# LSTM weights prepared beside a batch-norm layer, a layer's output added to X between the next layer's first convolutions, and the first LSTM pass run stream by stream

## The chip, the cores and the metric

The kernel runs on one NeuronCore of one Trainium2 chip. The metric is the device time of one execution in microseconds (us). The core has five engines that run side by side, each through its own list of instructions: TensorE (PE, matrix products and transposes), VectorE (DVE), ScalarE (ACT), GpSimd (POOL) and SyncE (SP, which issues the DMAs here). They meet only at semaphores. SBUF is the on-chip memory; PE writes into eight PSUM banks, called `bank_a[0..3]` and `bank_b[0..3]` here.

## The reference, cut to what matters

Four graph layers stand one behind another, each applied to a normalised copy of X and added to X; X is 16 batches x 512 nodes x 128 features, fp32. The change concerns the end of the third layer (two linear maps with batch norms) and the fourth (two convolutions, then four LSTM passes over windows of 1, 2, 3 and 4 nodes, each writing into the last node of its window).

```python
h = relu(layernorm(x))
x = x + _L2_gnn_ref(h, adj, W1, b1, g1, be1, W2, b2, g2, be2)
    #   agg = A_hat @ h;  z = relu(batchnorm(agg @ W1.T + b1));  batchnorm(z @ W2.T + b2)
h = relu(layernorm(x))
x = x + _L3_gnn_ref(h, adj, Wg0, bg0, Wg1, bg1, Wih, Whh, bih, bhh)

def _L3_gnn_ref(x, adj, ...):
    h = relu(einsum('ts,bsh->bth', adj, x @ Wg0 + bg0))
    h = relu(einsum('ts,bsh->bth', adj, h @ Wg1 + bg1))
    for p in range(1, MAX_SKIP + 1):              # 1, 2, 3, 4
        nw = Tv // p
        wins = h[:, :nw * p, :].reshape(Bv * nw, p, Hd)
        last = _lstm_last(Wih[p-1], Whh[p-1], bih[p-1], bhh[p-1], wins)
        h = h.at[:, arange(nw) * p + (p - 1), :].set(last.reshape(Bv, nw, Hd))
    return h
```

## The kernel before

Every fp32 matrix is kept as a sum of two parts, hi and lo, and a product is three matmuls (`split_matmul`: hi with hi, lo with hi, hi with lo). A product into PSUM is thus mostly followed by one copy on ACT (hi) and one subtraction on DVE (lo). The 16 batches go in 8 pairs. Each engine's program is written out by hand in the order in which it runs; nothing reorders it. Programs are cut into blocks (`nc.Block`), and at the end of a block all engines wait for each other. Line numbers are those of the profile.

`phase_b` has two blocks. The first convolves by pairs, multiplies with W1 and takes statistics. The second is the **batch-norm layer**: ACT (L1267) and DVE (L1296, L1298: two of four ring places of the second half) normalise, PE multiplies with W2 in whole fp32 (L1253, four products a batch `j`), ACT copies the product out with its bias (L1271), DVE takes statistics (L1303). PE and DVE run loops (`Fori`) there.

`phase_c` begins with a **preparation block**, L1373 on. SP loads the LSTM weights (`lstm_raw`) and small parameters. ACT applies the second batch norm batch by batch into `y_norm` (L1419), PE transposes it (L1400, four 128x128 blocks a batch), DVE adds the result to X (L1435). Then the seven weight matrices f = 0..6 are transposed by PE (L1407), copied by ACT (L1425) and subtracted by DVE (L1446), and the bias products (L1411) and their splits follow.

The **main block** runs the fourth layer in 4 turns (`GROUPS`) of two *streams*, s0 and s1, one pair each; s0 owns `bank_a`, s1 `bank_b`. Its head clears padding on DVE (`clear_pads`, L1853 to L1856), takes layer-norm statistics of the first pairs (POOL raises to -1/2), normalises and splits. The **first convolutions** of the two pairs are four sets of 12 matmuls, after which DVE writes the lo part of the sum (`s_agg_lo`, L1796; it raises the semaphore `drained`). `by_rows` multiplies with Wg0 (L1671, L42 to L44), and a turn begins with the second convolution (`conv_h1`) and `by_features`.

Then the **recurrence**: per stream 11 units n = 0..10, which are p=1 for batch 0 and 1 (n = 0, 1), p=2 steps 0 and 1 (n = 2, 3), p=3 (n = 4..6), p=4 (n = 7..10). A unit is: PE gate products (`lstm_step`), ACT gates (L1592, three or four), DVE cell (`s_c`, L1812 or L1821), ACT tanh (L1598), DVE output in three operations (`s_h_hi` L1839, `Y` L1841 which raises `has_h`, `s_h_lo` L1843). The gates of the next unit *of the same stream* wait for `has_h`. `ORDER` sets which unit follows which: n outside, streams inside, so the streams alternate. In between PE fills the next turn's first convolutions into the bank of the forget gate, which is free at that point (`FILL`, (stream, n) to batch); the unit behind it waits at its FORGET gate for `drained`.

`keep_warm` issues matmuls of 128 columns whose result nobody reads. The lines that set these orders:

```python
FILL = {(0, 2): 0, (0, 4): 1, (1, 4): 0, (1, 7): 1}
ORDER = [(s, n) for n in range(UN) for s in streams]
if ahead and g == FORGET and (s.number, n - 1) in FILL:
    pe.wait_ge(s.drained, 4 * (u + 1) + FILL[s.number, n - 1] + 1)
keep_warm(pe, bank_a[0], ident, 40)
```

Of the kernel before, what the change touches and what calls it, by code (L numbers as in the profile page):

```python
# [12 lines left out]
P = 128  # L13
# [50 lines left out]
def build(nc, x, adj, alpha, w, d, fc_w, fc_b, l1_w, l1_blin, l1_b, w1, b1, g1, be1, w2, b2, g2, be2,  # L64
# [13 lines left out]
    with top:  # L78
# [21 lines left out]
        with ExitStack() as middle:  # L100
# [983 lines left out]
def phase_b(nc, sb, sb_split, sem, passed, bank_a, bank_b, X, ident, pow_half, ah_t, Y2, bn2, ln2, layer2,  # L1084
            B, N, D, KT, PAIRS, HID):
# [3 lines left out]
    with ctx:  # L1089
# [7 lines left out]


        with ExitStack() as tmp:
# [22 lines left out]
            with nc.Block() as block:  # L1122

                @block.tensor
                def _(pe):
                    def conv(i, s):
# [24 lines left out]
                    product(PAIRS - 1)  # L1151

                @block.scalar
                def _(act):
# [22 lines left out]
                    for s in range(2):  # L1177
                        turn(PAIRS - 2 + s, s, False)

# [49 lines left out]
        with ExitStack() as tmp:  # L1229
# [3 lines left out]
            w2_full = sb(tmp, "w2_full", [P, HID, D])  # L1233
            has_w2, z_by_act, z_shifted, z_by_dve = sem("has_w2"), sem("z_by_act"), sem("z_shifted"), sem("z_by_dve")
# [7 lines left out]
            with nc.Block() as block:  # L1242
                @block.tensor
                def _(pe):
# [12 lines left out]
                    for s in range(RING):  # L1257
                        product(0, s, True)
                    with pe.Fori(1, B // RING) as t:
                        for s in range(RING):  # L1260
                            product(t, s, False)

# [29 lines left out]
                def _(dve):  # L1292
                    def norm(t, s):
                        y = hidden(RING * t + s, 1)
# [10 lines left out]

                    dve.tensor_tensor(w2_full[:, :, :], as_f32(w2_t.hi), as_f32(w2_t.lo), ALU.add).then_inc(has_w2, 1)
                    for s in BY_DVE:
                        norm(0, s)
                    with dve.Fori(1, B // RING) as t:
# [13 lines left out]
def phase_c(nc, sb, sb_split, sem, passed, bank_a, bank_b, X, ident, pow_half, at, Y2, bn2, rows_sum,  # L1323
# [639 lines left out]
```

## Time and profile before

| | |
|---|---|
| device time, median of 3 runs | 1171.6 us (1171.39 to 1174.71) |
| the profiled execution: its time | 1170.99 us |
| the profiled execution: its span | 1169.2 us |
| busy: PE / DVE / ACT / POOL | 1056.3 / 847.3 / 590.9 / 82.8 us |
| batch-norm layer's second block | 654.4 to 690.2 |
| preparation block | 690.2 to 712.7 |
| head of the main block, to the first `conv_h1` | 712.7 to 744.9 |
| four turns, to the end | 744.9 to 1169.2 |

The span goes from the first to the last instruction; the time has 1.8 us more. A row of the timeline gives start and length of one instruction, or of a run of like ones (`x4`), and in brackets how long the engine had stood idle and what ended that. Matmuls overlap, so the distance between two starts, not the length of a row, is what one costs. PEclk is the granted clock as a share of full speed: 1.00 stands for 2.4 GHz, 0.50 for 1.2 GHz.

### The profile page before, as it was taken

What the parts mean: (1) busy time and instruction counts of PE and PEld (TensorE: products, weight loads), DVE (VectorE), ACT (ScalarE), POOL (GpSimd) and SP (SyncE); (2) the same over time, 40 slices, a digit from 0 to 9 for tenths busy, and PEclk for the clock granted to TensorE, in tenths of its full rate; (3) what the DMA queues carried; (4) which work ended last, traced back from release to release, by engine and by line L of the source; (5) the groups of instructions that cost most, each with busy time, mean ns of one, the idle gap of its engine ahead of it and who ended that gap; (6) DMA issues with size and microseconds to landing.
All of it is one profiled execution on the core that took longest, in us unless ns stands there. A gap on an engine that the chain in (4) does not pass through costs nothing. (4 is left out here: it accounts for less than half of the span.)

```text
span 1169.2 us, 16762 instructions
## 1 busy us (share of the span) xinstructions
PE 1056.3 (90%) x5437; PEld 874.1 (75%) x5437; DVE 847.3 (72%) x2104; ACT 590.9 (51%) x1160; POOL 82.8 (7%) x90
## 2 busy tenths in 40 slices
PE   5899999999999999995899777989998999999986
PEld 5777878787877777784688346869886887798786
DVE  6735777676767777578896668667787785776777
ACT  2323445353535352434354772387747755763764
POOL 0002020202020110102000001100010000000000
PEclk9999999999999999998899898999999999999998
DMA  7000000000000000000000030000010001001001
GB/s 189 10 1 1 1 0 0 0 0 0 0 0 0 0 0 0 0 1 0 1 1 0 1 72 1 1 1 1 1 37 1 1 1 36 1 1 37 0 1 36
DMA packets 27556, 12.74 MB, mean 11 GB/s; under 512 B 7152, under 2 KB 26480, under 8 KB 27504
## 3 DMA queue, kind: packets, MB, share of 16 engines
q1 hardware_dynamic: 27504, 12.09, 4.1%
q8 instruction: 28, 0.46, 0.2%
q14 instruction: 24, 0.20, 0.1%
HBM read 7.89 MB, written 4.19 MB: 10 GB/s over the span
## 5 line engine op out<-in xcount | busy, mean ns | idle before, releaser
L868 DVE TENSOR_TENSOR Y<-bank_a,Y 128x512 f32<-128x512 f32 x48 | 33.1, 689 | 87.8 <-PE bank_a L44 87.8
L1598 ACT ACTIVATE Y<-s_c 128x512 f32<-128x512 f32 (+2 forms) x88 | 45.5, 517 | 80.5 <-DVE s_c L1821 51.9
L741 ACT ACTIVATE Y<-Y,neg_max 128x512 f32<-128x512 f32 x64 | 46.1, 721 | 78.5 <-DVE neg_max L909 76.4
L1592 ACT ACTIVATE Y<-bank_a,gate_bias 128x512 f32<-128x512 f32 (+2 forms) x156 | 76.3, 564 | 10.4 <-PE bank_a L1705 9.7
L1592 ACT ACTIVATE Y<-bank_b,gate_bias 128x512 f32<-128x512 f32 (+2 forms) x156 | 75.6, 562 | 8.3 <-PE bank_b L1705 8.1
L165 POOL TENSOR_TENSOR ln_rstd<-ln_var,pow_half 128x8 f32<-128x8 f32 (+1 forms) x24 | 39.4, 1640 | 504.2 <-DVE ln_var L159 504.2
L173 ACT ACTIVATE Y<-X,ln_shift,ln_rstd 128x128 f32 (+1 forms) x128 | 51.0, 482 | 34.9 <-POOL ln_shift L167 34.9
L1839 DVE TENSOR_TENSOR s_h_hi<-Y 128x512 fp32r<-128x512 f32 (+2 forms) x64 | 35.2, 550 | 37.3 <-ACT Y L1598 37.3
L572 PE MATMUL bank_b<-ident,Y 128*128 128x128 f32 x320 | 46.0, 280 | 14.4 <-ACT Y L741 7.2
L572 PE MATMUL bank_a<-ident,Y 128*128 128x128 f32 x384 | 53.6, 275 | 5.8 <-ACT Y L173 2.5
L42 PE MATMUL bank_a<-x_t_hi,R_hi 128*128 128x512 f32 x144 | 57.1, 397 | 0.0
L44 PE MATMUL bank_a<-x_t_hi,R_lo 128*128 128x512 f32 x144 | 56.9, 395 | 0.0
L43 PE MATMUL bank_a<-x_t_lo,R_hi 128*128 128x512 f32 x144 | 56.9, 395 | 0.0
L729 ACT ACTIVATE probs_t_hi<-bank_b 128x512 fp32r<-128x512 f32 x48 | 27.0, 600 | 56.8 <-PE bank_b L572 56.8
L572 PEld LDWEIGHTS bank_b<-ident,Y 128*128 128x128 f32 x320 | 37.6, 143 | 20.6 <-DVE Y L929 10.3
L572 PEld LDWEIGHTS bank_a<-ident,Y 128*128 128x128 f32 x384 | 44.3, 141 | 10.6 <-issue 3.0
L717 ACT ACTIVATE x_t_hi<-bank_a 128x512 fp32r<-128x512 f32 x48 | 26.2, 596 | 51.0 <-PE bank_a L572 42.3
L42 PE MATMUL bank_a<-at_hi,g_rows_hi 128*128 128x512 f32 x128 | 50.9, 398 | 0.0
L44 PE MATMUL bank_a<-at_hi,g_rows_lo 128*128 128x512 f32 x128 | 50.7, 396 | 0.0
L43 PE MATMUL bank_a<-at_lo,g_rows_hi 128*128 128x512 f32 x128 | 50.6, 395 | 0.0
L1841 DVE TENSOR_TENSOR Y<-Y 128x258 f32<-128x258 f32 (+3 forms) x88 | 48.3, 549 | 3.0
L909 DVE CUSTOM_DVE_ANT_0 Y<-Y 128x512 f32<-128x512 f32 x64 | 42.7, 686 | 0.0
(408 smaller groups left out, 3244.4 us busy)
## 6 DMA issues: line engine op xcount, KB each, us to landing
X<-in_x_dram SPq DMA_DIRECT2D x16, 256.0 KB, 4.4
out_dram<-X SPq DMA_DIRECT2D x16, 256.0 KB, 2.6
adj_rows<-in_adj_dram SPq DMA_DIRECT2D x1, 1024.0 KB, 6.0
lstm_raw<-in_L_gnn_Whh_dram SPq DMA_DIRECT2D x1, 768.0 KB, 7.9
w_raw<-in_L_gnn_W_dram SPq DMA_DIRECT2D x2, 128.0 KB, 2.2
wg_raw<-in_L_gnn_Wg_dram SPq DMA_DIRECT2D x2, 64.0 KB, 5.2
bg_raw<-in_L_gnn_bg_dram SPq DMA_DIRECT2D x2, 64.0 KB, 3.9
w_raw<-in_L_gnn_w_dram SPq DMA_DIRECT2D x1, 64.0 KB, 5.2
```

The costliest lines, as they stand in the source:

```text
L42: pe.matmul(out, w.hi, x.hi, start=start, stop=False, skip_group_check=shared)
L43: pe.matmul(out, w.hi, x.lo, start=False, stop=False, skip_group_check=shared)
L44: return pe.matmul(out, w.lo, x.hi, start=False, stop=stop, skip_group_check=shared)
L165: pool.tensor_tensor(rstd, self.var[:, :], pow_half[:, :], ALU.pow).then_inc(self.has_rstd, 1)
L173: last = act.activation(self.rows[:, k, b, :], self.tile(X, pair, k, b), ACT.Identity, bias=self.of_tile(self.shift, n, t), scale=self.of_ ...
L572: last = pe.transpose(bank[:, k * P:(k + 1) * P], tile, ident[:, :])
L741: act.activation(probs[:, nt, :], scores[:, nt, :], ACT.Exp, bias=neg_max[:, b, nt:nt + 1], scale=-1.0, accum_out=row_sum[:, b, nt:nt + 1] ...
L909: dve.tensor_tensor_reduce(scores[:, nt, :], scores[:, nt, :], probs[:, nt, :], -1.0, 3.0e38, ALU.add, ALU.min, neg_max[:, b, nt:nt + 1]). ...
L1592: act.activation(dst, src, ACT.Tanh if g == CELL else ACT.Sigmoid, bias=gate_bias[:, p - 1, g:g + 1]).then_inc(s.gates_read, 1)
L1598: act.activation(dst, src, ACT.Tanh).then_inc(s.has_tc, 1)
L1839: dve.tensor_tensor(hi, tc_w, o_w, ALU.mult).then_inc(s.h_hi, 1)
L1841: dve.tensor_tensor(tc, tc, o, ALU.mult).then_inc(s.has_h, 1)
```

## The change

- **LSTM weights.** Both big DMAs are issued at the start of the first block of `phase_b`, into batches of `Y2` that this block has no use for. PE transposes all seven matrices behind its last product there, into seven banks; ACT copies six of the hi parts behind its own last work. The subtractions, the seventh copy and all work on `wg`, `bias` and `gate_bias` go to DVE in the batch-norm block, one piece a step (`extra`), and the four bias products to PE behind the product of batch 8. Both loops are written out there. The 12 small DMAs are issued at the start of that block.
- **Preparation block.** It is gone, and with it one meeting of all engines. ACT normalises y in place (batches 0 to 9, then s0's split, 10 and 11, s1's split, 12 to 15). PE's transposes go into two banks in turn (`Y_BANKS`), DVE's adds (`x2`) follow them, and both lie between the statistics, the splits and the first convolutions.
- **Padding** is cleared by POOL; the part that lies in y's place after the second pair's scales.
- **First pass.** `ORDER` runs units 0 and 1 of s0, then of s1, then alternates. `FILL` is moved and may name the other stream. In the last turn, which has nothing to fill, 10 warm-up matmuls stand at each of the four places; in the head 24 stand for 40.

```diff
+            with ExitStack() as late:
+                l3 = dict(wih_t=ah_t, whh_t=m1[:, 0:SKIP - 1, :], ...
...
+                def lstm_weights():
+                        pe.wait_ge(raw_in, 2 * 16)
+                        for f in range(W):
+                            if f >= 3:
+                                pe.wait_ge(y_read, Y * (PAIRS - 1) + f - 3 + 1)
+                            for g in range(GATES):
+                                last = pe.transpose(W_BANKS[f][:, g * P:(g + 1) * P], raw[:, f, g, :], ident[:, :])
...
                     product(PAIRS - 1)
+                    lstm_weights()
...
+                    for f in range(BY_ACT):
+                        act.wait_ge(s_filled, f + 1)
+                        act.activation(weights(f).hi, W_BANKS[f][:, :], ACT.Copy).then_inc(s_hi, 1)
...
-                    with pe.Fori(1, B // RING) as t:
+                    for t in range(1, B // RING):
                         for s in range(RING):
                             product(t, s, False)
+                            if (t, s) == (2, 0):
+                                pe.wait_ge(has_diag_rows, 1)
+                                pe.wait_ge(s_lo, W)
+                                for k in range(KT):
+                                    last = pe.matmul(bank_b[0][:, k * P:(k + 1) * P], bg_raw[:, 1, :], diag_rows[:, k, :],
...
                             product_stats(RING * (t - 1) + s)
+                            extra(RING * (t - 1) + s)
...
-    FILL = {(0, 2): 0, (0, 4): 1, (1, 4): 0, (1, 7): 1}
+    FILL = {(1, 2): (1, 0), (0, 4): (0, 0), (1, 4): (1, 1), (0, 7): (0, 1)}
+    WARM = 10
...
+        Y_BANKS = [bank_a[0], bank_b[0]]
+        Y_HEAD = 5
...
-        ORDER = [(s, n) for n in range(UN) for s in streams]
+        FIRST_PASS = 2
+        ORDER = [(s, n) for s in streams for n in range(FIRST_PASS)] + [(s, n) for n in range(FIRST_PASS, UN) for s in streams]
+        drained_before = {(of, n + 1): b for (_, n), (of, b) in FILL.items()}
...
+                norm_y(range(0, 10))
+                split_input(streams[0], 0)
+                norm_y(range(10, 12))
+                split_input(streams[1], 0)
+                norm_y(range(12, B))
...
+                def by_features(s, u):
+                    if u == 0:
+                        pe.wait_ge(x2_done, B)
...
+                    if ahead:
+                        conv_input(s, u + 1, b)
+                    else:
+                        keep_warm(pe, bank_of(s, AGG_0), ident, WARM)
...
-                keep_warm(pe, bank_a[0], ident, 40)
+                y_transposes(range(0, Y_HEAD))
+                keep_warm(pe, bank_a[3], ident, 24)
+                conv_input(s0, 0, 0)
+                y_transposes(range(5, 7))
+                conv_input(s1, 0, 0)
...
+                by_rows(s0, 0)
+                y_transposes(range(13, 14))
+                by_rows(s1, 0)
+                y_transposes(range(14, B))
```

What the new order does is seen at three places. First DVE at the start of the fourth layer. Before, when the preparation block is over (`s_h_hi`, `s_h_lo`, `Y` are the cleared paddings, `s_ln_*` the layer-norm statistics):

```order
720 L1853 MEMSET s_h_hi 128x2x2
721 L1854 MEMSET s_h_lo 128x2x2
722 L1855 MEMSET Y 128x516
723 L1856 MEMSET Y 128x516
724 L1853 MEMSET s_h_hi 128x2x2
725 L1854 MEMSET s_h_lo 128x2x2
726 L1855 MEMSET Y 128x516
727 L1856 MEMSET Y 128x516
728 L150 BN_STATS s_ln_stats<-X 128x6 [waits s0_has_pads,s1_has_pads]
729 L150 BN_STATS s_ln_stats<-X 128x6 x7
730 L155 BN_AGGR s_ln_mv<-s_ln_stats 128x2 [waits s0_ln3_has_stats]
```

Now (`X<-bank` is the add of one batch, which waits for PE's transposes, `yt_filled`):

```order
713 L1952 TENSOR_TENSOR X<-bank_a,X 128x4x128 [waits yt_filled]
714 L1952 TENSOR_TENSOR X<-bank_b,X 128x4x128 [waits yt_filled]
715 L1952 TENSOR_TENSOR X<-bank_a,X 128x4x128 [waits yt_filled]
716 L1952 TENSOR_TENSOR X<-bank_b,X 128x4x128 [waits yt_filled]
717 L154 BN_STATS s_ln_stats<-X 128x6 [waits x2_done]
718 L154 BN_STATS s_ln_stats<-X 128x6 x7
719 L159 BN_AGGR s_ln_mv<-s_ln_stats 128x2 [waits s0_ln3_has_stats]
720 L159 BN_AGGR s_ln_mv<-s_ln_stats 128x2 x7
721 L162 TENSOR_SCALAR s_ln_neg_mean<-s_ln_mv 128x8 [waits s0_ln3_has_mv]
722 L163 TENSOR_SCALAR s_ln_var<-s_ln_mv 128x8
723 L1952 TENSOR_TENSOR X<-bank_a,X 128x4x128 [waits yt_filled]
724 L154 BN_STATS s_ln_stats<-X 128x6 [waits x2_done]
```

The paddings are gone from DVE, four adds stand ahead of the statistics of s0, and one between those and the statistics of s1.

Second, PE at the same place. Before, from the bias products that end the preparation (`s_f` is the split input of the first convolution):

```order
931 L1411 MATMUL bank_b<-diag_rows,bg_raw 128x128 [waits has_diag_rows]
932 L1411 MATMUL bank_b<-diag_rows,bg_raw 128x128 x3
933 L1373 UNCONDITIONAL_BRANCH
934 L1657 UNCONDITIONAL_BRANCH [waits barrier_Pool_Activation_PE_DVE_SP_release]
935 L50 MATMUL bank_a<-ident 128x128 x40
936 L42 MATMUL bank_a<-at_hi,s_f_hi 128x512 [waits s0_f_lo]
937 L43 MATMUL bank_a<-at_lo,s_f_hi 128x512
938 L44 MATMUL bank_a<-at_hi,s_f_lo 128x512
```

Now (`Y` is the normalised y, transposed for DVE's adds):

```order
922 L1811 MATMUL bank_b<-ident,Y 128x128 [waits x2_done,has_y]
923 L1811 MATMUL bank_b<-ident,Y 128x128 x3
924 L1811 MATMUL bank_a<-ident,Y 128x128 [waits x2_done,has_y]
925 L1811 MATMUL bank_a<-ident,Y 128x128 x3
926 L50 MATMUL bank_a<-ident 128x128 x24
927 L42 MATMUL bank_a<-at_hi,s_f_hi 128x512 [waits s0_f_lo]
```

The transposes wait for the add two batches back (`x2_done`), since there are two banks; no work on weights is left ahead of the first convolution.

Third, ACT at the first LSTM pass of a turn: gates (`Y<-bank,gate_bias`) and tanh (`Y<-s_c`). Before:

```order
297 L1592 ACTIVATE Y<-bank_a,gate_bias 128x512 [waits s0_relu_lo]
298 L1592 ACTIVATE Y<-bank_a,gate_bias 128x512 [waits s0_gates_full] x2
299 L1598 ACTIVATE Y<-s_c 128x512 [waits s0_has_c]
300 L1592 ACTIVATE Y<-bank_b,gate_bias 128x512 [waits s1_gates_full,s1_relu_lo]
301 L1592 ACTIVATE Y<-bank_b,gate_bias 128x512 [waits s1_gates_full] x2
302 L1598 ACTIVATE Y<-s_c 128x512 [waits s1_has_c]
303 L1592 ACTIVATE Y<-bank_a,gate_bias 128x512 [waits s0_gates_full,s0_has_h]
304 L1592 ACTIVATE Y<-bank_a,gate_bias 128x512 [waits s0_gates_full] x2
305 L1598 ACTIVATE Y<-s_c 128x512 [waits s0_has_c]
306 L1592 ACTIVATE Y<-bank_b,gate_bias 128x512 [waits s1_gates_full,s1_has_h]
307 L1592 ACTIVATE Y<-bank_b,gate_bias 128x512 [waits s1_gates_full] x2
308 L1598 ACTIVATE Y<-s_c 128x512 [waits s1_has_c]
```

Now:

```order
283 L1596 ACTIVATE Y<-bank_a,gate_bias 128x512 [waits s0_has_pads]
284 L1596 ACTIVATE Y<-bank_a,gate_bias 128x512 [waits s0_gates_full] x2
285 L1602 ACTIVATE Y<-s_c 128x512 [waits s0_has_c]
286 L1596 ACTIVATE Y<-bank_a,gate_bias 128x512 [waits s0_gates_full,s0_has_h]
287 L1596 ACTIVATE Y<-bank_a,gate_bias 128x512 [waits s0_gates_full] x2
288 L1602 ACTIVATE Y<-s_c 128x512 [waits s0_has_c]
289 L1596 ACTIVATE Y<-bank_b,gate_bias 128x512 [waits s1_gates_full,s1_relu_lo]
290 L1596 ACTIVATE Y<-bank_b,gate_bias 128x512 [waits s1_gates_full] x2
291 L1602 ACTIVATE Y<-s_c 128x512 [waits s1_has_c]
292 L1596 ACTIVATE Y<-bank_b,gate_bias 128x512 [waits s1_gates_full,s1_has_h]
293 L1596 ACTIVATE Y<-bank_b,gate_bias 128x512 [waits s1_gates_full] x2
294 L1602 ACTIVATE Y<-s_c 128x512 [waits s1_has_c]
```

The second unit of s0 (the second group on `bank_a`) now follows directly on the first, and its gates wait for the `has_h` of that unit.

## Rows read from the trace of the kernel before

**Rows 1.** Windows: start:end, length; busy by engine; clock; DMA share; GB/s.
```profile
654.40:690.20 35.80, 29.66 (x64) 12.87 (x64) 19.33 (x38) 27.29 (x40) 0.55 (x1) 0.92 0.00 1
690.20:712.70 22.50, 15.76 (x101) 12.23 (x101) 19.52 (x37) 16.01 (x24) 0.00 (x0) 0.89 0.45 94
712.70:745.10 32.40, 30.40 (x185) 27.53 (x186) 23.22 (x105) 6.26 (x9) 7.47 (x8) 0.92 0.01 1
...
963.40:1065.60 102.20, 98.75 (x570) 87.18 (x567) 76.42 (x135) 62.04 (x120) 0.00 (x0) 1.00 0.04 11
1065.60:1169.20 103.60, 85.53 (x464) 75.03 (x462) 75.22 (x133) 57.26 (x112) 0.00 (x0) 0.91 0.07 21
```

**Rows 2.** Timeline of DVE, preparation: start, length, instruction, idle before.
```profile
692.36 0.69 DVE L1435 TENSOR_TENSOR X<-bank_b,X 128x512 f32 x1 [2.68 <-PE bank_b L1400]
...
703.51 0.41 DVE L1437 TENSOR_TENSOR wg_lo<-wg_raw,wg_hi 128x256 fp32r<-128x256 f32 x1
...
712.70 0.06 DVE L1853 MEMSET s_h_hi<- 128x4 f32 x1 [0.33 <-PEq L1373]
...
714.52 0.49 DVE L1856 MEMSET Y<- 128x516 f32 x1
```

**Rows 3.** Groups by shape, preparation: busy time, mean ns; idle before, releaser.
```profile
L1435 DVE TENSOR_TENSOR X<-bank_b,X 128x512 f32 x16 | 10.8, 690 | 3.1 <-PE bank_b L1400 3.0
...
L1407 PE MATMUL bank_a<-ident,lstm_raw 128*128 128x128 f32 x28 | 3.8, 280 | 1.5 <-DVE wih_t_lo L1446 1.2 <-DMA bhh_col<-in_L_gnn_bhh_dram 0.3
...
L1411 PE MATMUL bank_b<-diag_rows,bg_raw 128*128 128x128 f32 x8 | 1.1, 275 | 0.0
```

**Rows 4.** Timeline of PE, the products of the batch-norm layer (W2).
```profile
656.08 4.33 PE L1253 MATMUL bank_a<-Y,w_full 128*128 128x512 f32 x5 [6.16 <-ACT Y L1267]
...
659.63 26.11 PE L1253 MATMUL bank_a<-Y,w_full 128*128 128x512 f32 x60
```

**Rows 5.** Groups by shape, DVE's statistics in the batch-norm block.
```profile
L1303 DVE BATCH_NORM_STATS2 stats<-Y x12 | 8.3, 694 | 10.7 <-ACT Y L1271 10.7
```

**Rows 6.** Windows around idle stretches of PE (columns as in rows 1).
```profile
656.10:660.10 4.00, 4.00 (x5) 1.80 (x6) 0.57 (x2) 2.09 (x4) 0.00 (x0) 0.51 0.00 0
...
763.00:765.10 2.10, 0.05 (x1) 0.05 (x1) 1.93 (x3) 2.08 (x5) 1.37 (x2) 1.00 0.00 0
765.90:769.30 3.40, 3.40 (x10) 2.64 (x9) 1.78 (x3) 3.21 (x6) 0.00 (x0) 0.51 0.00 0
```

**Rows 7.** Timeline of PE, head: fourth convolution, products by rows, second convolution.
```profile
735.03 0.39 PE L42 MATMUL bank_b<-at_hi,s_f_hi 128*128 128x512 f32 x1
...
737.78 0.39 PE L1671 MATMUL bank_a<-bias_hi,ones_diag 128*128 128x512 f32 x1
...
744.93 0.45 PE L42 MATMUL bank_a<-at_hi,s_h_hi 128*128 128x512 f32 x1
```

**Rows 8.** Timeline of ACT, third turn of the recurrence.
```profile
982.19 0.63 ACT L1598 ACTIVATE Y<-s_c 128x512 f32<-128x512 f32 x1
...
985.63 0.63 ACT L1598 ACTIVATE Y<-s_c 128x512 f32<-128x512 f32 x1 [1.08 <-DVE s_c L1812]
...
1002.81 2.43 ACT L1592 ACTIVATE Y<-bank_a,gate_bias 128x512 f32<-128x512 f32 x4 [1.07 <-PE bank_a L1705]
...
1040.54 0.58 ACT L1571 ACTIVATE s_agg_hi<-bank_b 128x512 fp32r<-128x512 f32 x1
```

**Rows 9.** Timeline of DVE, the same turn.
```profile
983.58 0.69 DVE L1841 TENSOR_TENSOR Y<-Y 128x512 f32<-128x512 f32 x1
...
984.91 0.68 DVE L1812 TENSOR_TENSOR s_c<-Y 128x512 f32<-128x512 f32 x1
```

**Rows 10.** Waits of PE, first three turns: us in total, times, longest.
```profile
PE bank_a L42 <- DVE s_agg_lo L1796: 5.0, 3, 1.7
...
PE bank_b L42 <- DVE s_agg_lo L1796: 2.7, 3, 1.1
```

**Rows 11.** Timeline of PE, last turn.
```profile
1092.74 0.47 PE L1701 MATMUL bank_a<-s_h_hi,wih_t_hi 128*128 128x512 f32 x1 [2.92 <-DVE s_h_hi L1839]
```

More of the change, by code:

```diff
@@ L1293, in norm @@
                     def norm(t, s):
-                        y = hidden(RING * t + s, 1)
+                        y = Y1[:, 1, RING * t + s, :]
                         n = dve_done[-1] * t + dve_done[s]
@@ L1623, in turn @@
                         split_input(s1, 1)
+                        for s in streams:
+                            act.wait_ge(s.has_pads, 4)
                     for s, n in ORDER:
@@ L1655, in _ @@
                         scales(s, u)
+                    if u == 1:
+                        pool.wait_ge(x2_done, B)
+                        apart(pool, passed)
+                        for s in streams:
+                            clear_gate_pads(s)
             @block.tensor
@@ L1725, in lstm_step @@
                             pe.wait_ge(s.gates_read, READS * u + before[users[-1]] + gates_of(UNITS[users[-1]][1]).index(g) + 1)
-                        if ahead and g == FORGET and (s.number, n - 1) in FILL:
-                            pe.wait_ge(s.drained, 4 * (u + 1) + FILL[s.number, n - 1] + 1)
+                        if ahead and g == FORGET and (s.number, n) in drained_before:
+                            pe.wait_ge(s.drained, 4 * (u + 1) + drained_before[s.number, n] + 1)
                         if p == 1:
@@ L1743, in out_rows_of, with fill @@
                         last.then_inc(s.out_filled, 1)
-                def fill(s, u, n):
+                def fill(at, u, n, ahead):
+                    of, b = FILL[at.number, n]
+                    s = streams[of]
                     users = [k for k in range(n) if FORGET in gates_of(UNITS[k][1])]
@@ L1759, in turn @@
                     for s, n in ORDER:
-                        if ahead and (s.number, n) in FILL:
-                            fill(s, u, n)
+                        if (s.number, n) in FILL:
+                            fill(s, u, n, ahead)
                         lstm_step(s, u, n, ahead)
@@ L1909, in _ @@
                     split_input(s, 0)
-                for s in streams:
-                    dve.engine_nop().then_inc(s.x_done, 1)
-                    dve.engine_nop().then_inc(s.has_h_full, 1)
-                for b in range(PAIR):
-                    for s in streams:
-                        agg(s, 0, AGG_0, 0, (b,))
-                        if b == 0:
-                            statistics(s, 1)
-                for s in streams:
-                    head(s, 0)
+                x2(range(5, 7))
+                agg(s0, 0, AGG_0, 0, (0,))
+                x2(range(7, 8))
+                dve.wait_ge(x2_done, 6)
+                statistics(s0, 1)
+                agg(s1, 0, AGG_0, 0, (0,))
+                x2(range(8, 10))
+                dve.wait_ge(x2_done, 8)
+                statistics(s1, 1)
+                agg(s0, 0, AGG_0, 0, (1,))
+                x2(range(10, 12))
+                agg(s1, 0, AGG_0, 0, (1,))
+                x2(range(12, 13))
+                head(s0, 0)
+                x2(range(13, 14))
+                head(s1, 0)
+                x2(range(14, B))
+                dve.wait_ge(x2_done, B)
                 for u in range(GROUPS):
```

274 lines of the change are left out of this document (139 added, 135 removed).

## The prediction

> **What bounds the kernel now.** I read the table of windows first, one window a stage, since the busy shares of the whole span mix stages with different limits [rows 1]. In the batch-norm block PE is busy 29.66 of 35.8 us, and the missing 6.2 lie ahead of its first product [rows 4]: from there PE sets the pace, 60 products in 26.11 us, 4 a batch, 1.74 us a batch. In the preparation block DVE is busy 19.52 of 22.5 us, in the head of the main block 23.22 of 32.4; there PE's 30.40 are flattered by warm-up matmuls. In the turns PE is busiest (98.75 of 102.2 in the third), but the last turn, which has nothing to fill, has 85.53 of 103.6 and is no shorter. So a turn is not bound by the sum of PE's work alone: a chain through ACT and DVE is nearly as long. The timelines of the engines then tell what the chains are.
>
> **Part 1, the first block of phase_b.** The 28 weight transposes (3.8 us [rows 3]) go behind PE's last product. PE stands idle there for 6.16 us [rows 4], while DVE and POOL finish the batch norm, and the transposes fit. ACT's six copies of some 0.6 us follow its own end in the same gap. Cost 0. What changes is the clock: after the 6.2 us of idling the first products ran at 0.51 for 4 us [rows 6]. With transposes in the gap PE would idle for about 2.4 us (6.2 minus 3.8). After an idle stretch of 2.1 us at 763.0 the clock also fell, to 0.51 [rows 6], so I expect most of the slow products to remain: between 0 and -2 us, taken -0.3.
>
> **Part 2, the batch-norm block.** PE gets the four bias products: eight records, two for each fp32 product, 1.1 us [rows 3]. PE is the limit there, so all of it counts: +1.1. DVE gets what filled it from 703.51 to 712.37 without a gap [rows 2] (712.70 less the 0.33 of the block's end), 8.9 us, and two copies that ACT had or that are new, some 1.0: 9.9 us. Its cover: DVE waits 10.7 us for ACT in the 12 steps of the loop [rows 5]. Three of the subtractions go ahead of the steps. The cover is thin: at some steps the extra work (1.23 us at most) exceeds that step's 0.9 us. DVE's half of the normalising runs one ring of four batches ahead, so I take a passing delay as hidden; uncovered, the excess would be at most some 3 us. With parts 1 and 2 together: **+0.6, from -1 to +3**.
>
> **Part 3, preparation and head.** Before, the first `conv_h1` starts at 744.93 [rows 7], 54.7 us after 690.2. What DVE has to do up to then stays, but for what part 2 took away and the paddings. Removed from DVE's list in one piece are 703.51 to 712.70 (weights, biases, the block's end) and 712.70 to 715.01 (the paddings; the last starts at 714.52 and takes 0.49) [rows 2]: 9.2 + 2.3 = 11.5 us. It stood on the path: DVE has the adds ahead of it, the statistics behind it, and no gap in it. What remains, counted from 690.2: 2.2 until the first add can start [rows 2], 10.8 of adds [rows 3], 23.2 - 2.3 = 20.9 of the head's own work [rows 1], and waits. Before, the waits in the head come to 32.4 - 23.2 = 9.2 us [rows 1]. If they stay as long, conv_h1 starts at 2.2 + 10.8 + 20.9 + 9.2 = 43.1, a gain of 11.6, the same as 11.5 removed.
>
> They can get shorter, because eleven of the 16 adds now lie where DVE used to wait. The floor is then DVE's work without waits, 33.9, and PE's: 64 transposes of 0.136 us (3.8 / 28 [rows 3]) are 8.7, four first convolutions of 2.75 are 11.0 and the products by rows 7.15 [rows 7], and 24 warm-ups of two records each, priced like transposes, 6.5: 33.4 as well. Two engines with 34 us each that hand work to and fro cannot both be full; 38 is the best I think possible, a gain of 16.7. They can get longer: with two banks a transpose waits for the add two batches back, that add stands behind statistics of about 2.7 us on DVE, and a first convolution stands behind the transpose on PE. If two such round trips were fully exposed, 5 us, the gain would be 6. I take **-11.5, from -6 to -16**, since ACT's batches 0 to 9 are normalised early and leave only adds and transposes to fit.
>
> A block's end goes too. It cost DVE 0.33 us [rows 2], which is in the 9.2. By the Trainium skill ("Runtime: NRT & Kernel Launch", section "Instruction fetch mechanics") a taken branch to a place outside the instructions already fetched forces a fetch before the engine goes on; by that the removed block and the loops written out would be worth more than 0.33 and the time would come out below 1163; the row shows no more than 0.33 at this boundary.
>
> **Part 4, the recurrence.** *First pass.* With the streams alternating, tanh follows tanh at 3.44 us (982.19, 985.63 [rows 8]). Within one stream the next gates wait for `has_h`, which the second output operation gives at 983.58 + 0.69 = 984.27 [rows 9]; then two gates (1.22, half of the four at 1002.81 [rows 8]) and the cell product with its way to tanh (985.63 - 984.91 = 0.72 [rows 8, 9]) follow: tanh at 986.2, and with two handovers between the engines at 986.3 to 986.4, some 4.15 after the one before. Two of the four steps of a turn are now of that kind: +1.5 us a turn up to (s0,2). *What gives it back.* At (s0,3) ACT waited 1.07 for PE [rows 8], and PE for the drained bank (up to 1.7 [rows 10]); with the fill moved to (s1,2), one unit later, that wait goes. So I expect the two orders level again by p=3, within some 0.25 us. *The fill at (s0,7)* for (s1,7): DVE and ACT drain it behind the units queued there (before, ACT's part at 1040.54, after one more unit's gates and tanh [rows 8]), and the FORGET gate of (s0,8) comes soon after. I take a new wait of 1.1 in the third turn, and none in turns 0 and 1, where ACT has the next pair's normalising in its list and is later than PE anyway. *Last turn:* no fills, so nothing gives the 1.5 back but the warm clock: PE idled 2.92 us at 1092.74 [rows 11], and warm-up matmuls keep part of what the clock lost there (the turn's mean is 0.91 [rows 1]). Taken +0.7. Sum: 0.25 + 0.25 + 1.1 + 0.7 = **+2.3, from 0 to +8**.
>
> **Sum.** +0.6 - 11.5 + 2.3 = -8.6. The profiled execution took 1170.99, so 1162.4; the median of the three runs stands 0.6 above it: **1163.0**.
>
> **Rivals.**
> *A, the turns are bound by PE.* PE is busy for 98.75 of 102.2 us in the third turn. If its own waits are what a turn pays, the moved fills remove 5.0 + 2.7 us over three turns [rows 10], and the first pass costs nothing. Then +0.6 - 11.5 - 7.7 + 0.7 = -17.9: **1153.7**. For it: the busy share. Against: at (s0,3) and many later units ACT does not run late, and the last turn with 13 us less of PE work is longer than the third.
> *B, slower.* The first pass runs within one stream and nothing gives its 1.5 back; PE, which now waits longer at (s1,1), idles past 2 us there, and its clock falls as it did after 763.0, to 0.51 for 3.4 us [rows 6], half of which is lost: 1.7. Four turns: 4 x (1.5 + 1.7) = 12.8. The late drain at (s0,8) is waited for in all three turns that fill, at the 1.7 of the longest such wait [rows 10]: 5.1. Then +0.6 - 11.5 + 17.9 = +7.0: **1178.6**. It decides from the point where the recurrence loses more than 10.9; beyond 14.4 the loss can be measured. For it: the clock fell after both idle stretches of rows 6. Against: PE has gate products of the other stream queued between, and (s0,3) had 1.07 to give. By the Trainium skill ("TensorE: Matmul & The Clock Gate", section "What's actually happening") the throttled clock is the default and activity releases it; the fall after 763.0 agrees, and by that rule the warm-up matmuls of the last turn would win back what 1092.74 lost, some 1.5 us below my sum.
> *C, the head does not overlap.* Adds and transposes take turns over two banks and hold up the convolutions, the round trips of part 3: the gain is 5 to 6. Then +0.6 - 5.5 + 2.3 = -2.6: **1169.0**, within 0.3% of before.
> *D, DVE is late in the batch-norm block* and PE waits for its half of the normalising: +3 instead of +0.6, **1165.4**.
>
> **How the numbers follow.** A difference of 0.3%, 3.5 us, is about what a measurement can tell from none. My forecast, within 1157 to 1167: 0.56; A: 0.17; B: 0.07; C: 0.14; D: 0.06. Faster by over 0.3% (under 1168.1) are the forecast, A, D and some of C: 0.85. Within 0.3%: most of C and a milder B, 0.09. Slower: 0.06. The range reaches over A to 1153 and over C to 1169.5; what lies below A or towards B is left out, less than 2 in 10.
>
> **What would show it.** In the profile after: PE's products of W2 without a wait inside, and a pace of 1.74 us a batch; the first conv_h1 some 43 us after the end of the batch-norm block; the four adds and the statistics of s0 done by about 11 us after it; no `drained` wait of PE at (s0,3); a 4.19 us step between the two tanh of a stream; and a wait of PE at the FORGET gate of (s0,8) in the third turn. The forecast is wrong if DVE shows long waits for `yt_filled` in the head, if PE's granted clock in the turns falls below 1.00, or if the third turn is shorter than 100 us.

## The result and the profile after

| | before | changed |
|---|---|---|
| median | 1173.19 us (13 runs, 1170.43 to 1175.5) | 1168.87 us (13 runs, 1166.27 to 1172.01) |
| ratio, 95% interval | 1 | 0.9962, [0.995, 0.9974] |
| the profiled execution: time, span | 1170.99, 1169.2 us | 1167.46, 1165.5 us |

The kernel is 4.5 us faster by the ratio, where 8.6 were forecast. In the two profiled executions it is 3.7 us of span, and they show where: the head gained 12.2 us and the recurrence gave 8.3 of them back. The windows of the changed kernel (columns as in rows 1) are the batch-norm layer, the head, the third and the last turn:

```profile
653.97:689.90 35.93, 30.08 (x72) 13.62 (x72) 28.60 (x63) 27.30 (x40) 0.55 (x1) 0.95 0.09 8
689.90:732.72 42.82, 35.78 (x216) 31.18 (x217) 29.89 (x111) 18.18 (x26) 7.77 (x12) 0.88 0.00 1
...
954.90:1060.40 105.50, 101.40 (x570) 90.07 (x567) 76.85 (x135) 62.07 (x120) 0.00 (x0) 0.97 0.04 11
1060.40:1165.50 105.10, 92.58 (x544) 83.03 (x542) 75.46 (x133) 57.28 (x112) 0.00 (x0) 0.93 0.07 21
```

The batch-norm layer is 35.93 us long, with DVE busy for 28.60 of it where it was busy for 19.33 [rows 1]. The turns are the surprise: counted from its first `conv_h1` to that of the next, the third is 105.5 us long and was 102.2; the last is 105.1 and was 103.6. PE's mean clock in the third is 0.97, where it was 1.00.

The timeline of PE in the changed kernel gives the ends of these stages:

```profile
656.22 4.29 PE L1293 MATMUL bank_a<-Y,w_full 128*128 128x512 f32 x6 [3.10 <-ACT Y L1327]
...
705.99 0.50 PE L42 MATMUL bank_a<-at_hi,s_f_hi 128*128 128x512 f32 x1 [4.16 <-DVE s_f_lo L1842]
...
732.72 0.48 PE L42 MATMUL bank_a<-at_hi,s_h_hi 128*128 128x512 f32 x1
```

PE's first W2 product stands at 656.22 [rows 4: 656.08], y's first normalisation at 690.20 as before, and the first `conv_h1` at 732.72, which is 42.5 us after it [rows 7: 54.7]. DVE's part of that head:

```profile
692.21 0.69 DVE L1952 TENSOR_TENSOR X<-bank_a,X 128x512 f32<-128x512 f32 x1 [2.33 <-PE bank_a L1811]
...
695.64 1.63 DVE L154 BATCH_NORM_STATS2 s_ln_stats<-X 128x6 f32<-128x128 f32 x8
...
711.07 0.69 DVE L1952 TENSOR_TENSOR X<-bank_b,X 128x512 f32<-128x512 f32 x1 [0.72 <-PE bank_b L1811]
...
714.72 0.69 DVE L1952 TENSOR_TENSOR X<-bank_b,X 128x512 f32<-128x512 f32 x1 [1.60 <-PE bank_b L1811]
```

DVE has its first add at 692.21 [rows 2: 692.36], and the statistics of s0 begin 5.4 us after 690.2. Between the convolutions the adds do wait for PE, but for 0.7 and 1.6 us, and the convolutions run on.

**Where the recurrence lost it.** I took the start of every tanh from both timelines of ACT (88 in each) and subtracted. The first tanh of the recurrence is 12.0 us earlier (756.37 for 768.38), the last 3.7 (1155.51 for 1159.20). The table says what each turn lost: by how much its first tanh is ahead of the kernel before, less the same for its last. A further 0.1 to 0.2 a turn lies between turns. It has the experiments too, which come below; the *drain* of a fill is ACT's copy and DVE's subtraction of its sum, after which `drained` is raised. Each row is one trace.

| kernel | turn 1 | turn 2 | turn 3 | last turn |
|---|---|---|---|---|
| changed | +0.9 | +2.5 | +3.1 | +1.3 |
| e1 order and fills as before | +0.1 | 0.0 | 0.0 | +0.2 |
| e2 new order, fills as before | +1.4 | +2.1 | +2.2 | +1.0 |
| e3 order as before, new fills | +2.6 | +2.2 | +2.5 | +2.2 |
| e4 new order, four early fills | +1.9 | +2.7 | +1.7 | +3.5 |
| e5 changed, no warm-ups in the last turn | +1.0 | +2.5 | +3.2 | +3.3 |
| e12 changed, a warm-up before W2 | +1.0 | +2.3 | +1.8 | +1.1 |
| e9 new order, new fills, early drain | 0.0 | -0.1 | +0.3 | +1.3 |
| e10 e9, last turn as before | -0.1 | -0.1 | +0.3 | +0.3 |
| e11 e10, longer warm-up in the head | 0.0 | 0.0 | +0.1 | +1.3 |
| e13 e1, all drains early | -1.8 | -1.8 | -2.4 | +0.1 |
| e14 e13 with the new order | -0.4 | -0.4 | -1.0 | +1.6 |
| e15 e1, the drain of (s0,2) early | -1.3 | -1.3 | -1.3 | +0.1 |

Unit by unit the changed kernel's third turn starts 8.34 us ahead, is 6.95 ahead at (s0,2), 8.10 at (s0,3) and stays there to (s1,6); it is 6.39 ahead at (s0,8), 5.20 at (s1,8), and keeps that to the end. So the first pass costs 1.4 and gives nearly all of it back by (s0,3), and 2.9 are lost from n = 7 on. The first pass on ACT's timeline, third turn:

```profile
973.85 0.63 ACT L1602 ACTIVATE Y<-s_c 128x512 f32<-128x512 f32 x1
975.96 1.84 ACT L1596 ACTIVATE Y<-bank_a,gate_bias 128x512 f32<-128x512 f32 x3 [1.48 <-DVE Y L1894]
977.99 0.63 ACT L1602 ACTIVATE Y<-s_c 128x512 f32<-128x512 f32 x1 [0.18 <-DVE s_c L1865]
...
994.71 2.42 ACT L1596 ACTIVATE Y<-bank_a,gate_bias 128x512 f32<-128x512 f32 x4
```

Tanh follows tanh of one stream at 4.14 us, because the gates wait 1.48 for DVE's `Y` (L1894, which raises `has_h`). The gates of (s0,3) at 994.71 wait for nothing, where ACT waited 1.07 [rows 8]. ACT and then DVE at n = 7:

```profile
1029.29 1.21 ACT L1596 ACTIVATE Y<-bank_a,gate_bias 128x258 f32<-128x258 f32 x3 [1.39 <-PE bank_a L1735]
1030.63 0.42 ACT L1602 ACTIVATE Y<-s_c 128x258 f32<-128x258 f32 x1
1030.95 0.58 ACT L1575 ACTIVATE s_agg_hi<-bank_a 128x512 fp32r<-128x512 f32 x1
...
1035.24 1.58 ACT L1596 ACTIVATE Y<-bank_a,gate_bias 128x258 f32<-128x258 f32 x4 [1.42 <-PE bank_a L1735]
```

```profile
1032.00 0.43 DVE L1896 TENSOR_TENSOR s_h_lo<-Y,s_h_hi 128x258 fp32r<-128x258 f32 x1
1032.35 0.69 DVE L1849 TENSOR_TENSOR s_agg_lo<-bank_a,s_agg_hi 128x512 fp32r<-128x512 f32 x1
```

The fill's matmuls in front of (s0,7) ended at about 1028.3. ACT's copy of their sum (`s_agg_hi`) starts only at 1030.95, behind the unit's gates and tanh, and DVE's subtraction at 1032.35, behind the unit's output. PE waits for that subtraction at the FORGET gate of (s0,8) in each of the three turns:

```profile
817.41 0.36 PE L42 MATMUL bank_a<-s_by_class_hi,ah_t_hi 128*128 128x258 f32 x1 [2.25 <-DVE s_agg_lo L1849]
...
925.63 0.55 PE L42 MATMUL bank_a<-s_by_class_hi,ah_t_hi 128*128 128x258 f32 x1 [2.24 <-DVE s_agg_lo L1849]
...
1033.18 0.36 PE L42 MATMUL bank_a<-s_by_class_hi,ah_t_hi 128*128 128x258 f32 x1 [1.92 <-DVE s_agg_lo L1849]
```

and its clock is, in windows behind the first, second and third of these waits, and behind a wait of 2.10 us at (s1,1):

```profile
817.50:820.90 3.40, 3.40 (x29) 3.40 (x30) 2.08 (x6) 1.99 (x5) 0.00 (x0) 1.00 0.00 0
926.40:928.60 2.20, 2.20 (x13) 2.20 (x12) 1.19 (x3) 0.00 (x0) 0.00 (x0) 0.50 0.00 0
1034.60:1038.00 3.40, 3.40 (x19) 3.40 (x18) 1.94 (x6) 2.00 (x5) 0.00 (x0) 0.51 0.00 0
979.40:982.80 3.40, 3.40 (x10) 2.65 (x11) 2.66 (x4) 1.58 (x3) 0.00 (x0) 0.60 0.00 0
```

After the wait of the first turn it stayed at 1.00 (2.4 GHz) and the turn lost 0.9 us from n = 7 on; after the other two it fell to half (1.2 GHz), and 2.2 and 2.9 were lost. 6.0 us of the 8.3 lie here.

The clock is a part of this price and not the whole. e12, which comes below, has the same recurrence, and in its third turn the same wait was followed by full speed:

```profile
1035.79 0.36 PE L42 MATMUL bank_a<-s_by_class_hi,ah_t_hi 128*128 128x258 f32 x1 [1.92 <-DVE s_agg_lo L1850]
...
1035.80:1039.20 3.40, 3.40 (x28) 3.40 (x29) 2.06 (x6) 1.90 (x5) 0.00 (x0) 1.00 0.00 0
```

There 1.5 were lost from n = 7 on. So of the 2.9 some 1.4 are the clock, and of the 2.2, beside the 0.9 of the first turn, some 1.3.

### The profile page after: what moved, and what is told of

Same layout as the page of the kernel before. It is cut to its first block and busy times, and to the rows that moved or that the text cites. A ratio compares the mean times of both kernels' runs of the same rounds, so it can differ in the third digit from the quotient of the medians.

```text
span 1165.5 us, 16643 instructions
## 1 busy us (share of the span) xinstructions
PE 1061.5 (91%) x5485; PEld 884.8 (76%) x5485; DVE 845.5 (73%) x2098; ACT 589.8 (51%) x1158; POOL 85.0 (7%) x98
## 5 line engine op out<-in xcount | busy, mean ns | idle before, releaser
L1894 DVE TENSOR_TENSOR Y<-Y 128x258 f32<-128x258 f32 (+3 forms) x88 | 48.3, 549 | 3.0
```

Source lines behind the costliest of these rows:

```text
L1894: dve.tensor_tensor(tc, tc, o, ALU.mult).then_inc(s.has_h, 1)
```

## The experiments

All kernels ran beside the kernel before. Ratios are to it; "us below" is the ratio times its 1173 us.

**The order and the fills, apart and together.** Four kernels, each the changed one with:

```diff
--- e1
+    FILL = {(0, 2): (0, 0), (0, 4): (0, 1), (1, 4): (1, 0), (1, 7): (1, 1)}
+        FIRST_PASS = 0
+                        if ahead and (s.number, n) in FILL:
--- e2
+    FILL = {(0, 2): (0, 0), (0, 4): (0, 1), (1, 4): (1, 0), (1, 7): (1, 1)}
--- e3
+        FIRST_PASS = 0
--- e4
+    FILL = {(0, 2): (0, 0), (1, 2): (1, 0), (0, 4): (0, 1), (1, 4): (1, 1)}
```

> The changed kernel with its recurrence as before: units alternate between the streams, the fills stand where they stood, no warm-up matmuls in the last turn. Weights and head stay changed. Theory T (the recurrence gives back 8.3 us of the head's 12.2: some 6 by the fill at (s0,7), whose drain PE waits for at the FORGET gate of (s0,8), 1.3 in the last turn and 0.9 in the others by the order of the first pass): 12 us below the kernel before, 8 below the changed one. Rival R1 (the order of the first pass alone costs the 8): the same here, 12 below. Rival R2 (the head's gain is lost whatever the recurrence looks like, since the turns begin in another relation of the streams): 4 to 6 below the kernel before.

> The changed kernel with only the fills put back: (0,2), (0,4) for s0 and (1,4), (1,7) for s1. T: the wait of PE at (s0,8) is gone, 5 to 6 us faster than the changed kernel, 10 below the kernel before; a drained wait at (s0,3) of up to 1.7 comes back, but ACT is later there by the first pass. R1: nothing is won, within 1 us of the changed kernel.

> The changed kernel with only the order of the first pass put back (streams alternate); the fills stay moved and the warm-up matmuls stay. T: the wait at (s0,8) stays; 1.3 to 2 us faster than the changed kernel, about 6 below the kernel before. R1: 8 us faster than the changed kernel, 12 below the kernel before.

> The changed kernel with all four fills at p=2 and p=3: (0,2) and (0,4) for s0, (1,2) and (1,4) for s1; none stands at n = 7. T: as with the fills put back, 5 to 6 us faster than the changed kernel, and no drained wait at n = 8. R1: within 1 us of the changed kernel.

| | ratio, 95% | us below |
|---|---|---|
| changed | 0.9962 [0.995, 0.9974] | 4.5 |
| e1 | 0.9897 [0.9883, 0.9912] | 12.1 |
| e2 | 0.9958 [0.9943, 0.9972] | 4.9 |
| e3 | 0.9961 [0.9946, 0.9976] | 4.6 |
| e4 | 0.9967 [0.9955, 0.9979] | 3.9 |

e1 shows the head's gain whole, and its turns lose nothing: the rival R2 falls. R1, the order alone, falls by e3, which has the old order and is no faster than the changed kernel. But e2, e3 and e4 missed what T said of them: putting back the order alone, or the fills alone, wins nothing that can be measured. T as I had put it, one cost for the fill and one for the order, was wrong: the two don't add up. By the table, with the fills as before the longer first pass is carried to the end of the turn (e2: 1.4 in the first turn; in turns 2 and 3 another 0.75 goes at (s0,2), behind a wait of PE of 2.1 us at (s1,1) and a clock of 0.65 in the 3.4 us after it), while with the moved fills it is given back and n = 7 is paid instead. In e4, where a fill stands at (s0,2) again, the first pass is carried too. With the order as before and the moved fills (e3), (s1,2) loses some 1.0 to 1.3: PE has waited 2.9 to 4.7 us at (s0,2), its clock is about half behind that, and the fill stands ahead of the gates of (s1,2). n = 7 costs another 1.2 to 1.5. e3 also shows the warm-up matmuls of the last turn in the way, in this row of PE:

```profile
1093.95 3.21 PE L50 MATMUL bank_b<-ident 128*128 128x128 f32 x20
```

The 10 matmuls (20 records) at (s1,2) take 3.2 us there, and the two units around them are 1.0 and 1.1 us later each. e1, whose last turn differs by having none, loses 0.2 in it for e3's 2.2.

**The drain at (s0,7).** e9 moves one step of the changed kernel: ACT's copy and DVE's subtraction for that fill stand ahead of unit (s0,7) in their lists. e5 drops the warm-ups of the last turn.

```diff
--- e9, on ACT (the same on DVE ahead of lstm_cell)
                     for s, n in ORDER:
+                        if ahead and (s.number, n) == (0, 7):
+                            of, b = FILL[s.number, n]
+                            agg(streams[of], u + 1, AGG_0, 0, (b,))
                         lstm_step(s, u, n)
...
-                        if ahead and (s.number, n) in FILL:
+                        if ahead and (s.number, n) in FILL and (s.number, n) != (0, 7):
--- e5
-                        if (s.number, n) in FILL:
+                        if ahead and (s.number, n) in FILL:
```

> The changed kernel with one step moved: the drain of the fill at (s0,7), ACT's copy and DVE's subtraction, stands ahead of unit (s0,7) in their lists, not behind it. Theory T (PE waits 2.0 to 2.3 us at the FORGET gate of (s0,8) because the drain is queued behind the unit's gates, tanh and output, and its clock falls after it): that wait goes to under 0.5 us, no granted clock of 0.5 follows, and the kernel is 5 to 6 us faster than the changed one. Rival (the fill's 2.75 us of matmuls ahead of unit (s0,7) are themselves the cost): at most 2 us faster.

> The changed kernel without the 10 warm-up matmuls at each of the four places of the last turn. In e3, where the streams alternate, the last turn lost 1.0 at the warm-ups of (s1,2) and 1.1 at the unit behind; in the changed kernel nothing was lost there. If the warm-ups hold the clock up, the last turn gets up to 1.5 us longer without them; if they stand in the way, up to 1 us shorter; if the chain through ACT and DVE hides both, within 0.5 us.

e9 has 0.9895 [0.9881, 0.9909], 12.3 us below the kernel before and 7.8 below the changed one, where T had said 5 to 6; the two intervals leave room for that. ACT's timeline and the window of PE at this place:

```profile
1025.84 0.60 ACT L1575 ACTIVATE s_agg_hi<-bank_a 128x512 fp32r<-128x512 f32 x1 [0.48 <-PE bank_a L44]
1026.75 1.21 ACT L1596 ACTIVATE Y<-bank_a,gate_bias 128x258 f32<-128x258 f32 x3 [0.31 <-PE bank_a L1738]
...
1030.60 1.56 ACT L1596 ACTIVATE Y<-bank_a,gate_bias 128x258 f32<-128x258 f32 x4
```

```profile
1026.00:1034.00 8.00, 8.00 (x68) 8.00 (x67) 6.32 (x15) 5.81 (x16) 0.00 (x0) 1.00 0.00 0
```

The copy now lies where ACT waited for PE anyway (0.48 us), PE waits for nothing in these 8 us, the clock stays at 1.00 there, and the filling turns lose 0.3 at most (table). So the place of the drain in two lists is the whole price of the fill at (s0,7), not its matmuls.

e5 has 0.9974 [0.9963, 0.9985]. Its interval overlaps the changed kernel's, which leaves the time open; in its trace the last turn loses 3.3 us instead of 1.3, with a clock of 0.89 in 1062 to 1169 for 0.93 in 1060 to 1165. That would mean that with the new order the warm-ups help, but it is not shown: e14 below has the new order and no warm-ups, and its last turn loses 1.6.

**The fills in the first pass.** e6 puts two of them where PE waits for ACT in it; e8 is e6 with the streams alternating. Both have no warm-ups.

```diff
+    FILL = {(0, 1): (0, 0), (1, 1): (1, 0), (0, 4): (0, 1), (1, 4): (1, 1)}
+        drained_before = {(of, max(n + 1, 3)): b for (_, n), (of, b) in FILL.items()}
...
+                    else:
+                        pe.wait_ge(s.relu_lo, 2 * PAIR * (u + 1))
```

> The changed kernel with the four fills at (s0,1), (s1,1), (s0,4), (s1,4) and no warm-ups: two stand where PE waits for ACT in the first pass run by streams (up to 2.1 us at (s1,1)), none at n = 7. T: no drain is waited for at n = 3 or n = 8, the longer first pass of 1.4 us a turn is given back in turns 0 to 2 as in the changed kernel and stays in the last: 1.5 to 2.5 us behind e1, so 9.5 to 10.5 below the kernel before. If the longer first pass is not given back: 4 x 1.4 behind e1, 6.5 below the kernel before.

> As e6, but with the units alternating between the streams as before: the fills lie in the first pass, which is not lengthened. If PE has the room there (it waited 1.1 at (s1,2) in the turn shown before), the drained wait of 1.7 at (s0,3) goes and with it the 1.07 that ACT waited there: up to 1 us a turn in three turns, so 12 to 15 us below the kernel before. If the fills' 2.75 us stand on the path of the first gates, 0 to 3 us behind e1, 9 to 12 below.

e6 missed: 0.996 [0.9938, 0.9982], its 12 runs spread from 1162.86 to 1175.76, and PE's waits moved to `s_by_class_hi` (7.6 us in three turns) and `s_h_hi` (6.2). Why it spreads I did not settle. e8 has 0.9902 [0.9885, 0.9919], 11.5 below: no better than e1, so what its fills remove at (s0,3) they cost in the first pass.

**The last turn, the head's warm-up, the W2 products.** e10 is e9 with the old order in the last turn and no warm-ups there. e11 is e10 with a longer warm-up in the head. e12 is the changed kernel with a warm-up behind the weight transposes.

```diff
--- e10 (on PE, ACT and DVE)
-                    for s, n in ORDER:
+                    for s, n in (ORDER if ahead else LAST):
--- e11
-                keep_warm(pe, bank_a[3], ident, 24)
+                keep_warm(pe, bank_a[3], ident, 44)
--- e12
                     lstm_weights()
+                    keep_warm(pe, bank_a[0], ident, 14)
```

> e9 (the drain of the fill at (s0,7) ahead of its unit) with the last turn as before: streams alternate there and no warm-up matmuls. In e9's trace the three turns with fills give back all of the longer first pass, and the last loses 1.34. T: that 1.3 is won, 13.5 us below the kernel before and 1.3 below e9. Rival (the last turn loses its 1.3 through the state in which the turns leave it, not through its own first pass): as e9, 12.2 below.

> e10 with 44 warm-up matmuls in the head instead of 24. In the changed kernel PE idles 4.16 us behind the 24 and the first convolution of s0 falls to half clock and takes 4.4 us instead of 2.75. If that stands on the path of the head, 1.5 us faster than e10; if the adds and statistics on DVE hide it, within 0.5 us; if the longer warm-up ends after s0's split input is there (it was at 705.9), up to 1 us slower.

> The changed kernel with 14 warm-up matmuls behind the weight transposes, in the 3.1 us in which PE waits for the batch norm. If the slow first products of W2 cost what their clock loses, 1 to 2 us faster than the changed kernel; if ACT's normalising sets the pace there, within 0.5 us of it.

e10: 0.9885 [0.9867, 0.9902], 13.5 below; its last turn loses 0.3 for e9's 1.3. T said so, but it stays open: the times of the two can't be told apart, and e11, whose last turn is the same, loses 1.3 in it. e11: 0.9891 [0.9877, 0.9905], not to be told from e10; PE's first convolution and first `conv_h1`, in e10 and then in e11:

```profile
707.23 0.80 PE L42 MATMUL bank_a<-at_hi,s_f_hi 128*128 128x512 f32 x1 [4.74 <-DVE s_f_lo L1846]
...
734.98 0.48 PE L42 MATMUL bank_a<-at_hi,s_h_hi 128*128 128x512 f32 x1
```

```profile
707.91 0.48 PE L42 MATMUL bank_a<-at_hi,s_f_hi 128*128 128x512 f32 x1
...
733.56 0.48 PE L42 MATMUL bank_a<-at_hi,s_h_hi 128*128 128x512 f32 x1
```

e11's convolution starts without a wait and takes 3.0 us at a clock of 1.00; e10's takes 5.5 at 0.50. `conv_h1` stands 41.7 us behind y (691.82) in e11 and 43.3 (691.68) in e10. So in the traces the slow convolution stood on the path and cost 1.5 us; e11's last turn lost 1.0 more than e10's, and no gain is left in the ratios. In the changed kernel's trace the clock fell during the convolution, which took 4.6 us, and `conv_h1` stands at 42.5.

e12: 0.9963 [0.9951, 0.9976], as the changed kernel. This does not tell what the slow first W2 products cost, because the warm-up did not hold the clock: PE still waited 1.95 us, and its clock was at half for 3.4 us of the products, in the changed kernel for 3.0. Two other traces tell it, e12's and e13's, whose code in this layer is the same. First the slow stretch of each, then the layer from ACT's first normalisation to y's:

```profile
658.80:662.20 3.40, 3.40 (x5) 1.35 (x4) 2.20 (x5) 2.17 (x4) 0.00 (x0) 0.50 0.53 27
655.95:691.80 35.85, 30.29 (x72) 13.56 (x72) 28.42 (x61) 27.30 (x41) 0.57 (x2) 0.95 0.09 8
```

```profile
659.00:665.20 6.20, 6.20 (x8) 2.58 (x9) 3.87 (x8) 3.37 (x5) 0.00 (x0) 0.50 0.47 29
657.34:694.57 37.23, 31.68 (x72) 14.11 (x72) 28.42 (x61) 27.30 (x40) 0.56 (x2) 0.91 0.09 8
```

2.8 us more at half clock made the layer 1.4 longer. So the slow products are paid in full, and by this an estimate for the 3.0 us of the changed kernel is 1.5.

**What the drained waits of the kernel before were worth.** e13 is e1 with every drain ahead of the unit beside it; e15 does this for (s0,2) alone; e14 is e13 with the order of the change.

```diff
--- e13, on ACT (the same on DVE ahead of lstm_cell); e15 with == (0, 2)
+                        if ahead and (s.number, n) in FILL:
+                            of, b = FILL[s.number, n]
+                            agg(streams[of], u + 1, AGG_0, 0, (b,))
                         lstm_step(s, u, n)
--- e14: e13 and
+        FIRST_PASS = 2
```

> e1 (weights and head changed, recurrence as before) with every drain of a fill ahead of the unit beside it on ACT and DVE. It asks what the drained waits of the kernel before were worth (5.0 and 2.7 us of PE's waits in three turns). Rival A of the prediction (turns bound by PE): up to 7 us faster than e1. If a chain through ACT and DVE is nearly as long, 0 to 2 us faster; if the early drain holds up the gates behind it on ACT, slower by up to 3.

> e1 with only the drain of the fill at (s0,2) ahead of its unit; the other three stay behind theirs. It tells which of e13's drains wins its 5.5 us: if the wait of 1.7 at (s0,3) is the price, as the waits of the kernel before say (5.0 us in three turns), 4 to 5 us faster than e1; if the four drains share it, 1 to 2 us.

> e13 (fills at their old places, every drain ahead of the unit beside it) with the order of the first pass of the change in all turns. If the longer first pass of 1.4 us a turn was given back in e9 because ACT waited for PE at p=2 and p=3, there is nothing left to give back once no drain is waited for, and it is carried: 4 x 1.4, some 5 us slower than e13, 13 below the kernel before. If PE stays the limit of the turns, the pass hides behind it in three turns: 1.4 us slower than e13, 17 below.

| | ratio, 95% | us below |
|---|---|---|
| e13 | 0.9838 [0.9826, 0.9851] | 19.0 |
| e15 | 0.9871 [0.9852, 0.989] | 15.1 |
| e14 | 0.9908 [0.9891, 0.9925] | 10.8 |

e13 is the fastest kernel of the study, 1155.51 us, and 6.9 us faster than e1 by the ratios: near the 7 that were put down for turns bound by PE, and far from 0 to 2. The same place on ACT in the third turn, first in e1, then in e13:

```profile
985.48 0.64 ACT L1575 ACTIVATE s_agg_hi<-bank_a 128x512 fp32r<-128x512 f32 x1
...
990.84 2.43 ACT L1596 ACTIVATE Y<-bank_a,gate_bias 128x512 f32<-128x512 f32 x4 [1.07 <-PE bank_a L1735]
```

```profile
983.25 0.58 ACT L1575 ACTIVATE s_agg_hi<-bank_a 128x512 fp32r<-128x512 f32 x1
...
991.74 2.37 ACT L1596 ACTIVATE Y<-bank_a,gate_bias 128x512 f32<-128x512 f32 x4
```

In e1 the copy `s_agg_hi` stands behind the tanh of (s0,2), and the gates of (s0,3) wait 1.07; in e13 it stands ahead of that unit, and the gates wait for nothing. e15 says that this one drain is 1.3 us a turn (3.0 in all by the ratios, between the two values expected), e13 that the others bring 0.5 to 1.1 more. e14 answers the last question: without a drained wait to give it back, the longer first pass is carried through every turn, 1.4 to 1.6 more than e13 in each: 5.8 in the traces, and 8 by the ratios, whose intervals leave room for it. So PE does not bound the turns once the drains are early, or the pass would hide behind it.

## Why the prediction missed, step by step

**Parts 1 and 2, inside their range.** The layer from ACT's first normalisation to y's took 35.64 us (654.56 to 690.20) for 35.81: +0.6 was forecast, -0.2 came, inside -1 to +3. The bias products took the 1.05 us of PE that were priced. PE's idle stretch fell from 6.16 to 3.10, not 2.4. From PE's first to its last product it is 0.4 us longer than before (29.49 for 29.06), and the way from there to y is 0.6 shorter, which was not priced. DVE was never late enough to stop PE: rival D falls. How long the clock stays at half in these products differs between executions and alone moves the layer by 1.4 (e12 beside e13), so that the size came out near is in part luck.

**Part 3, right in its sum, by two errors that nearly cancel.** 43.1 was worked out for the first `conv_h1`, 42.5 came; -11.5 was forecast, -12.2 came, and e1 shows it whole in the time. But the sum had all 16 adds ahead of `conv_h1`, and two of them run behind it: DVE is busy for 29.9 us in the head's window, for 31.7 in the sum. The waits were assumed to stay at 9.2 and were 10.6 (42.82 less 29.89, less the 2.3 ahead of the first add). Rival C falls as a mechanism, since the head gained twice its 5.5; that its 1169.0 is within 0.2 us of the measured median is luck.

**Part 4, the step that failed: "The fill at (s0,7)".** It was priced at 1.1 in the third turn "and none in turns 0 and 1, where ACT has the next pair's normalising in its list and is later than PE anyway". The runs showed 0.9, 2.2 and 2.9, 6.0 in all. Some 2.7 of it are the clock, the rest is the wait itself. The mechanism was named, the drain queued behind a unit on ACT and DVE; two things in it were not. ACT was not later than PE in the first two turns, normalising or not: at (s0,8) it waited 1.28 us for PE in the first and 2.59 in the second. And the clock fell behind two of the three waits.

```profile
928.86 1.57 ACT L1596 ACTIVATE Y<-bank_a,gate_bias 128x258 f32<-128x258 f32 x4 [2.59 <-PE bank_a L1735]
```

Rival B had the right price for this step: the late drain at (s0,8) waited for in all three filling turns, 5.1 us. It had the fall of the clock too, but put it behind the wait at (s1,1). There it came as well: PE waited 2.10 us and the clock was 0.60 in the 3.4 us behind it:

```profile
979.34 0.48 PE L42 MATMUL bank_b<-s_h_hi,ah_t_hi 128*128 128x512 f32 x1 [2.10 <-ACT Y L1596]
```

but in the changed kernel it left no more than 0.3, since by (s0,3) the turn was level again; in e2, where the fill stands at (s0,2), it cost the 0.75. The term *Last turn* was +0.7 for +1.3.

**First pass, right, and its reason too.** 4.15 us were worked out for the step within a stream, 4.14 came; "level again by p=3, within some 0.25" came as 0.05 to 0.26. e2, e14 and e15 show the reason: the longer pass costs its 1.4 wherever the fill at (s0,2) stays or is drained early; in the changed kernel the moved fill takes away a wait at (s0,3) that is worth 1.3 a turn (e15), and the two cancel.

**Rival A** had a point that matters: the drained waits are paid for. Against it I held that ACT is not late at most units. e13 wins 5.5 us in its trace's recurrence by removing them; A had said 7.7. Its other half, that the first pass costs nothing, falls by e14. The changed kernel removes the same waits, spends what they give on the longer first pass, and makes a new one.

**Sum.** With +6.0 for the fill and +1.3 for the last turn, part 4 becomes some +8 and the profile's -3.7 follows. The median, 1168.87, lies inside the wide range but above the 1157 to 1167 of the forecast itself, and the gain is about half of the one forecast.

## What to carry to other kernels

When a step is moved so that an engine has work during a wait, look up where its *consumers* stand in their own lists: a drain that is written behind a unit is as late as that unit, and whoever needs the bank waits for both. Moving the drains in the two lists, with the recurrence of the kernel before (e13 beside e1, 6.9 us) and in the changed one (e9, 7.8), was worth more than moving the work they belong to. And an order that costs 1.4 us looks free when the same change takes away a wait of 1.3 beside it: undo two edits apart *and* together before pricing either. Look also whether an experiment did to the chip what it was meant to, as e12's warm-up did not, before reading its time.

## What was not expected of the hardware

A wait of 2.25 us at (s0,8) left the clock at full speed in the first turn, one of 2.24 in the second was followed by half speed, and so was one of 1.92 in the third. In e12 the same wait of 1.92 in the third turn left it at full speed. The length of the wait alone did not tell which. What a fall costs depends on who is late behind it: 1.3 to 1.4 us at (s0,8), at most 0.3 at (s1,1) in the changed kernel and 0.75 there in e2, 1.5 in the head's first convolution (e10 beside e11), and half a us for each us of it in the W2 products (e12 beside e13).

The code ahead of the batch-norm layer is the same in e2 and e13, yet ACT's first normalisation in it started at 652.1 us and at 657.3 us in their profiles. Stages are therefore compared here from their own start, and the times by the ratios.
